# Adapter stage: what VectorE does at each of the four marks of an adapter

**Trace summary.** The page is one execution under the profiler, slowest core; times in us unless marked ns, Lnnn a source line. Parts: engine busy times, 40 slices in busy tenths (PEclk is TensorE's granted clock), DMA queues, the critical chain, the costliest instruction groups (busy, mean ns, idle before and its releaser), DMA issues.

```text
span 1270.1 us, 22217 instructions
## 1 busy us (share of the span) xinstructions
PE 1190.5 (94%) x6284; PEld 1047.5 (82%) x6285; DVE 976.4 (77%) x715; ACT 293.1 (23%) x302; POOL 188.6 (15%) x101
## 2 busy tenths in 40 slices
PE   1899999999999969999999999999978996999996
PEld 1799999999999958888888888888867885888785
DVE  7787857888866559999599997929599569929940
ACT  2344433333333311111111111111111110111110
POOL 2000000000000002222222122223212221222120
PEclk9999999999999989999999999999998997999999
DMA  6477777999999836777657776736576657647721
GB/s 170 152 231 236 242 234 240 280 281 273 275 295 268 277 106 168 191 191 192 160 151 196 198 198 157 185 104 168 145 170 163 162 135 170 173 116 172 168 76 44
DMA packets 154840, 238.60 MB, mean 188 GB/s; under 512 B 14114, under 2 KB 112546, under 8 KB 154786
## 3 DMA queue, kind: packets, MB, share of 16 engines
q1 hardware_dynamic: 90882, 134.61, 40.2%
q10 hardware_dynamic: 63904, 103.31, 28.0%
HBM read 170.46 MB, written 70.03 MB: 189 GB/s over the span
## 4 chain that ended last, share of the span: by engine, by line
issue 83%; POOL 7%; PE 6%; DVE 2%; DVEq 1%; POOLq 0%; DMA 0%; SPq 0%; ACT 0%
POOL u_split L381 7%; PE prod_ps L1157 6%; DVE wt L870 0%; DVE wt L866 0%; DVE raw L859 0%; POOLq L383 0%; DVEq L989 0%; DMA c_sb<-in_L_cond_C_dram 0%; DVEq L967 0%; POOL big L369 0%; DVE exps L597 0%; DVE small L597 0%; DVE exps L589 0%; ACT res L515 0%; POOLq L379 0%
## 5 line engine op out<-in xcount | busy, mean ns | idle before, releaser
L1157 PE MATMUL prod_ps<-wt,u_split 128*128 x3312 | 759.7, 392 | 35.5 <-DVE wt L870 23.1
L1157 PEld LDWEIGHTS prod_ps<-wt,u_split 128*128 128x128 f32 x3312 | 627.1, 189 | 167.8 <-issue 36.8
L1082 PE MATMUL prod_ps<-t_split,u_split 128*128 128x400 f32 (+7 forms) x2304 | 376.0, 320 | 1.4 <-ACT t_split L438 1.4
L1082 PEld LDWEIGHTS prod_ps<-t_split,u_split 128*128 128x128 f32 x2304 | 362.7, 190 | 10.7 <-ACT t_split L438 1.5
L381 POOL TENSOR_TENSOR u_split<-plain,u_split 128x1024 fp32r<-128x1024 f32 x69 | 179.5, 2601 | 1032.5 <-ACT u_split L508 1032.5
L861 DVE STREAM_TRANSPOSE turned<-raw 128x2048 f32<-128x2048 f32 x64 | 264.8, 4137 | 2.2
L960 DVE STREAM_TRANSPOSE plain<-xn 128x1024 f32<-128x1024 f32 x69 | 146.5, 2123 | 123.3 <-POOL u_split L381 122.9
L515 ACT COPY res<-prod_ps 128x1024 f32<-128x1024 f32 x69 | 70.2, 1017 | 611.4 <-PE prod_ps L1157 583.6
L870 DVE TENSOR_TENSOR wt<-turned,wt 128x2048 f32 (+1 forms) x64 | 154.6, 2415 | 8.6 <-DVE wt L866 0.6
L839 DVE COPY_PREDICATED x_in<-live,prod_ps 128x912 f32<-128x912 uint8 x64 | 76.9, 1201 | 54.3 <-PE prod_ps L1082 54.0
L760 DVE TENSOR_TENSOR u_split<-turned_ps,u_split 128x1024 fp32r<-128x1024 f32 x64 | 78.1, 1221 | 49.8 <-ACT u_split L444 49.7
(11 more groups left out here) (159 smaller groups left out, 114.8 us busy)
## 6 DMA issues: line engine op xcount, KB each, us to landing
raw<-in_L_cond_weight_dram SPq DMA_DIRECT2D x256, 256.0 KB, 4.9
xn<-x_dram ACTq DMA_DIRECT2D x138, 256.0 KB, 4.2
out_dram<-res ACTq DMA_DIRECT2D x138, 256.0 KB
x_in<-in_x_dram SPq DMA_DIRECT2D x64, 512.0 KB, 4.8
strip<-kpad_dram SPq DMA_DIRECT2D x64, 512.0 KB, 6.0
x_dram<-x_in ACTq DMA_DIRECT2D x64, 512.0 KB, 6.3
kpad_dram<-kmat SPq DMA_DIRECT2D x3, 64.0 KB, 4.3
kpad_dram<-kmat SPq DMA_DIRECT2D x2, 32.0 KB, 1.8
```

Of the source, the lines that this page charges most:

```text
L1082: ins = T.matmul(acc[:, lo:hi], u[:, lhs, m, :], t[:, rhs, lo - P * m:hi - P * m], start=(m == 0 and (lhs, rhs) == (0, 0)), stop=(P * m + ...
L1157: ins = T.matmul(prod_ps[:, s, HALF * half:HALF * half + HALF], u_split[s][:, lhs, c, :], wt[:, bass.ds(at_buf + at_w, HALF)], start=(c == ...
```

**Timings so far.**

| what | value |
|---|---|
| PE busy, share of span | 1190.5 us, 94% |
| DVE busy, share of span | 976.4 us, 77% |
| adapter matmuls L1157 | x3312, 759.7 us, idle before them 35.5 us |
| of that idle time, ended by DVE L870 (splits) | 23.1 us, 3 times, longest 10.6 us |
| of that idle time, ended by ACT L508 (first tile of the stage) | 12.4 us, once |
| DVE transpose of a piece, L861 | x64, mean 4137 ns |
| DVE transpose of a tile's rows, L960 | x69, mean 2123 ns; idle before them 123.3 us, nearly all ended by POOL L381 |
| ACT high part of a tile, L508 | x69, mean 1052 ns |

**Task.**

```python
x = x + ssm(x, log_dt, C, log_A_real, A_imag, D, length)      # (128, 64, 1024)
w = weight[adapter_ids]                                       # 16 matrices, one choice for each batch
x = x + einsum('bsi,boi->bso', x, w)
```

**Modification.** Mark 0 only splits piece 0. Mark 1 turns piece 2, splits piece 1, waits for the tile before, and splits piece 2. Mark 2 turns and splits piece 3. Mark 3 turns two pieces, 0 and 1, of the matrix two ahead. So four pieces are still turned and split for each adapter, but the last split comes with the third mark. Ahead of the stage's loop two pieces of matrix 2 are turned where one was. The semaphore `second_half_free` is gone: its place is taken by the wait for `tile_done` ahead of split 2.

```diff
             def make_pieces(t, step):
                 with dve.If(dve.snap(step % ON // MAKE, min_val=0, max_val=ON // MAKE - 1)):
                     w = dve.snap(step % NA, min_val=0, max_val=NA - 1)
-                    for k in range(PIECES):
-                        with dve.If(dve.snap(step // (MAKE * 2 ** k) % 2, min_val=0, max_val=1)):
-
-                            if k + 1 < PIECES:
-                                matrix_piece(w + 1, k + 1, 0, (w + 1) * PIECES + k + 1)[0]()
-                            else:
-                                with dve.If(dve.snap((w * -1 + 2 * NA - 3) // NA, min_val=0, max_val=1)):
-                                    matrix_piece(w + 2, 0, 0, (w + 2) * PIECES)[0]()
-                            _, high, low = matrix_piece(w + 1, k, (w + 1) % 2, (w + 1) * PIECES + k)
-                            if k == 0:
-
-
-                                dve.wait_ge(half_done, t + FREE)
-                            if k == 2:
-                                dve.wait_ge(second_half_free, w)
-                            high()
-                            low()
-                            if k == 0:
-
-                                dve.wait_ge(tile_done, t + FREE)
-                                dve.sem_inc(second_half_free, 1)
+
+                    def turn_piece(k):
+                        matrix_piece(w + 1, k, 0, (w + 1) * PIECES + k)[0]()
+
+                    def split_piece(k):
+                        for part in matrix_piece(w + 1, k, (w + 1) % 2, (w + 1) * PIECES + k)[1:]:
+                            part()
+
+                    def due(k):
+                        return dve.If(dve.snap(step // (MAKE * 2 ** k) % 2, min_val=0, max_val=1))
+
+                    with due(0):
+
+                        dve.wait_ge(half_done, t + FREE)
+                        split_piece(0)
+                    with due(1):
+                        turn_piece(2)
+                        split_piece(1)
+
+                        dve.wait_ge(tile_done, t + FREE)
+                        split_piece(2)
+                    with due(2):
+                        turn_piece(3)
+                        split_piece(3)
+                    with due(3):
+                        with dve.If(dve.snap((w * -1 + 2 * NA - 3) // NA, min_val=0, max_val=1)):
+                            for k in range(2):
+                                matrix_piece(w + 2, k, 0, (w + 2) * PIECES + k)[0]()
...
-            matrix_piece(2, 0, 0, len(TURN_AT))[0]()
+            for k in range(2):
+                matrix_piece(2, k, 0, len(TURN_AT) + k)[0]()
```

More of the change, by code:

```diff
@@ L204, in cond_resid_kernel @@
         w_high = sem("w_high")
-        second_half_free = sem("second_half_free")
         w_ready = sem("w_ready")
```

**After the run.** The edit saved 1.4% of the run time.

The changed kernel takes 1254.42 us (median of 4 runs, 1253.34 to 1257.26) where the kernel before takes 1272.5 us (4 runs): 0.9858 of it, with a 95% interval of 0.9839 to 0.9876. That is 18.1 us less; 15.9 were forecast (1272.88, the time known then, to 1257).

What follows compares the result with a forecast made beforehand. TensorE was taken to bound the adapter stage: each long gap gives 7.4 us, the short one 1.9, in all 16.6, against 1 us for a load; from 1272.88 to 1257 us, range 1249 to 1266.

Steps and rivals of the forecast that it cites:

- The gaps are waits for the last split; 16.6 us of them will go: Adapter stage: TensorE's three later gaps each end with a matrix's last low split; the change removes 16.6 us of them.
- 1.9 us of gap stay ahead of the first tile: First long gap: VectorE finishes split 3 at 947.5, TensorE ran dry at 945.57, so 1.9 us stay.
- the delay of VectorE by GpSimd: First long gap: VectorE's operation that meets GpSimd takes some 2.0 us longer than its 0.45.
- Both long gaps alike: Adapter stage: each of the two long gaps, 10.55 and 10.64 us, gives 7.4 us.
- the uneven marks pass: Stretches without gaps: VectorE has idle time before the rows' transposes, so uneven work per mark should pass; no size given.
- A new wait of 1.3 us for the rows, behind the two turnings: After the first tile: rows ready at 959.7, tile ends at 958.4, so TensorE newly waits 1.3 us.
- 1 us for the load of the second turning: Second of the two turnings: its 1 MB load starts only when turning 3 frees its slot; 1 us taken.
- The case feared most: Some fourteen adapters: late load holds up the rows' transpose, 2.5 us each, 35 against 23 saved, 1285 us; slower 0.05.

**Why the time fell by a little more than forecast.**

The main cause: TensorE bounds the adapter stage and ran dry behind adapters with only two or three tiles, because VectorE had not yet split the last piece of the next matrix. (VectorE makes a matrix in four pieces; it turns each, an addition and a transpose, and then splits it into a high and a low part.) The change puts the last split ahead of the turnings for the matrix two ahead and does one turning more for that matrix beforehand. Measured from the moment when TensorE ran dry, the split came 9.9 us earlier at the first long gap (0.43 us behind it instead of 10.36) and 6.9 us earlier at the second (3.58 instead of 10.46). In the profiles the gaps fell from 23.09 to 6.52 us; these 16.57 us are most of the 18.1 us by which the median fell. Two runs show the parts. With only the order at the last mark exchanged, the first long gap fell from 10.55 to 6.21 us; with two pieces turned ahead but the last split still behind one turning, to 4.71; with both, to 0.62.

- "The gaps are waits for the last split; 16.6 us of them will go": the mechanism was right, and the sum too (16.57), but neither half of it. For each long gap 3.2 us were to stay. In the first, 0.62 for the matrix and 1.76 for the rows stayed; in the second 3.77 and 0.37. The two errors cancel, so that the sum came out is luck.
- "1.9 us of gap stay ahead of the first tile": 0.62. The mis-sized term is the delay of VectorE by GpSimd, taken as 2.0 us from the kernel before. There a short operation stood opposite the beginning of GpSimd's pass. After the change a turning's transpose stood there, which was not delayed, and the split behind it met only the end of that pass: 1.69 us instead of 1.19, a delay of 0.5. The two runs named above show the same term: both put equally many steps ahead of the last split, but the one with only the order exchanged has the delay of 2.05 us (a short operation of 2.50 us) and the other one of 0.48, and their first gaps differ by 1.50 us (6.21 and 4.71).
- "Both long gaps alike": this step failed. 7.4 us of each were to go; of the first 8.2 went and of the second 6.5. With it failed the step that the uneven marks pass because VectorE has idle time before it transposes rows: that held in the first 43 tiles, but behind the first gap VectorE worked from 959.39 to 1004.67 with no pause over 0.21 us. Rows that come late hold up ScalarE, which works in order: it can't copy out the finished tile while it waits for the next tile's rows to take their high part (CAST). It waited twice for long, behind the two turnings (10.94 us, to 961.51) and behind the mark that turns one piece and splits two (4.58 us, to 983.03). Its work in the tiles that lead to the second gap:
```profile
961.51 1.05 ACT L507 CAST u_split<-plain 128x1024 fp32r<-128x1024 f32 x1 [10.94 <-DVE plain L959]
...
968.38 1.02 ACT L514 COPY res<-prod_ps 128x1024 f32<-128x1024 f32 x1 [5.82 <-issue]
...
977.43 1.02 ACT L514 COPY res<-prod_ps 128x1024 f32<-128x1024 f32 x1 [7.08 <-issue]
...
983.03 1.06 ACT L507 CAST u_split<-plain 128x1024 fp32r<-128x1024 f32 x1 [4.58 <-DVE plain L959]
...
990.59 1.02 ACT L514 COPY res<-prod_ps 128x1024 f32<-128x1024 f32 x1 [6.51 <-issue]
...
1001.51 1.02 ACT L514 COPY res<-prod_ps 128x1024 f32<-128x1024 f32 x1 [6.95 <-issue]
...
1012.43 1.02 ACT L514 COPY res<-prod_ps 128x1024 f32<-128x1024 f32 x1 [6.67 <-issue]
...
1021.41 1.01 ACT L514 COPY res<-prod_ps 128x1024 f32<-128x1024 f32 x1 [7.02 <-issue]
...
1029.98 1.02 ACT L514 COPY res<-prod_ps 128x1024 f32<-128x1024 f32 x1 [6.60 <-issue]
...
1039.55 1.02 ACT L514 COPY res<-prod_ps 128x1024 f32<-128x1024 f32 x1 [7.62 <-PE prod_ps L1164]
```
  TensorE's tiles end at 961.2 and then 10.92 us apart, from 973.9 to 1039.4 (962.99 + 87.33 / 8 for each). The copies start 7.2, 3.5, 5.8, 5.8, 5.8, 3.8, 1.5 and 0.1 us behind these ends: the first lateness had half gone when the second wait for rows renewed it. A late ScalarE, whose copies follow each other in 8.6 to 9.0 us here, comes nearer by only some 2 us a tile. Through ScalarE's next high part and GpSimd's low part the lateness reached VectorE, which began the second two-tile adapter 22.4 us before TensorE ran dry (1027.95 to 1050.32), where it had 26.1 us for the first (923.36 to 949.45); in the kernel before it had 26.1 and 26.0. With the rows' transpose ahead of the two turnings, both of TensorE's waits for rows went and the second gap fell from 3.77 to 2.53 us: the rows behind the turnings are part of it. In that run, too, ScalarE waited 4.71 us for the rows behind the mark with two splits:
```profile
978.51 1.06 ACT L507 CAST u_split<-plain 128x1024 fp32r<-128x1024 f32 x1 [4.71 <-DVE plain L959]
...
986.08 1.02 ACT L514 COPY res<-prod_ps 128x1024 f32<-128x1024 f32 x1 [6.51 <-issue]
```
  The copy at 986.08 came 5.1 us behind its tile's end, and VectorE began the second two-tile adapter 23.7 us before TensorE ran dry, 2.4 less than for the first; the second gap exceeds the first by 1.94. So by the trace most of the other 2.53 us is lateness too; no run changed that mark alone, so this is not shown by experiment.
- "A new wait of 1.3 us for the rows, behind the two turnings": it came, as 1.76 and 0.37 us. Of the 1.76, 0.44 is the late load of the second turning.
- "1 us for the load of the second turning": VectorE waited 1.1 us for such loads, twice in the stage (0.44 and 0.70), both times just ahead of those late rows, so for TensorE this is inside the wait for the rows and no term of its own. The case feared most, a late load at each of some fourteen adapters, did not come: the first 43 tiles run without a gap as before, in 470.78 us against 469.56.
- No term was set for TensorE's clock; this is what the forecast of the stage lacked. Before, the matmuls behind the first long gap ran at a clock of 0.50 (1.2 GHz) for some 4 us, 9 of them in 3.88 us; after the gap of 0.62 us 17 ran in 3.93 us at 1.00 (2.4 GHz). At that pace 9 take 2.1 us, so this gap cost 1.8 us more than its length. The Trainium skill, "TensorE: Matmul & The Clock Gate", Part 1, puts it that "the default state is throttled, and activity releases the throttle"; the rows agree, with the low level right behind the gaps of 10.55 and 10.64 us and none behind 0.62. The length of a gap alone does not settle it: behind the gap of 1.90 us before the change the clock was 0.83 and then 0.56, and 17 matmuls took 5.24 us, while behind the 1.76 us after the change it stayed at 1.00. In all, the 1248 matmuls from the first long gap on took 4.57 us less (290.16 to 285.59). The 2064 ahead of it took 1.22 us more: behind the stage's first wait, as long as before, the clock was 0.50 for the first 3.33 us and 0.71 in the next 4 us, where it had been 0.61 in the first 3.99 us and then 1.00. That leaves the 3.35 us. In the two profiles the later start of the stage, 2.66 us, takes back most of them, so it is in part luck that the time came so near to the forecast.

**What to carry to other kernels.**

Where one engine prepares the next operand while another consumes the present one, look at the shortest consumer stretch, and put last of all, within it, the work that nobody waits for yet: one exchange of two steps was worth 10.6 us of gap here. Then ask what that work now stands in front of; here it was the rows of the next tile, and moving these ahead as well took the gaps from 6.52 to 3.12 us. A lateness on an engine that works in order and has only some 2 us of slack a tile is carried over several tiles, and one mark with more work than a tile lasts can renew it, so two equal stretches in the trace need not gain equally.

**What the runs showed of the hardware.**

Whether VectorE is held up by GpSimd depends, in these traces, on the operation that meets it. After the change a low split took 4.43 us opposite GpSimd's subtraction, where it takes 2.29 alone, while the transposes of `raw` kept their length (3.97 to 4.25 us, all 64 of them). First VectorE's rows, then GpSimd's:
```profile
927.55 4.16 DVE L860 STREAM_TRANSPOSE turned<-raw 128x2048 f32<-128x2048 f32 x1
...
962.75 4.43 DVE L869 TENSOR_TENSOR wt<-turned,wt 128x2048 f32 x1 [0.16 <-DVE wt L865]
```
```profile
929.84 2.40 POOL L380 TENSOR_TENSOR u_split<-plain,u_split 128x1024 fp32r<-128x1024 f32 x1 [8.57 <-ACT u_split L507]
...
962.64 2.39 POOL L380 TENSOR_TENSOR u_split<-plain,u_split 128x1024 fp32r<-128x1024 f32 x1 [17.64 <-ACT u_split L507]
```
The split began 0.11 us behind GpSimd's pass and took 2.14 us longer, about the 2.3 us that were left of that pass; the transpose from 927.55 to 931.7 overlapped another pass and was not stretched. The Trainium skill, "SBUF — State Buffer", section "SBUF: two separate sides", says that VectorE and GpSimd share a pair of ports as an exclusive lock: a VectorE operation in a 2-port mode or with two SBUF inputs competes for it with GpSimd, and the one that starts second waits for the whole instruction of the other. The row of the split, which has two SBUF inputs, agrees with it.
